# Attention stacks filled from the part tiles in SBUF, the key slots issued after the band's load, and six expert units in other places

## The chip, the cores and the metric

One core of a Trainium2 chip runs the whole program in one launch. The metric is device time in microseconds (us), the median of several runs. The engines are TensorE (PE), VectorE (DVE), ScalarE (ACT), GpSimd (POOL) and SyncE (SP), which here only issues DMAs.

## The reference, cut to what matters

Eight batches of 384 tokens (256 mixed, 128 looked up), 256 wide, go through three stages: an attention-free mix, an attention with a relative band, and eight experts of which every token uses a weighted few.

```python
h = concatenate([tok(x), W_E[x_txt] * 16], axis=1)
xn = layernorm(h)
q, k, v = xn @ Wq * 0.25, xn @ Wk, xn @ Wv      # 16 heads of 16
scores = q @ k.T + band(q @ emb_rel_k.T)        # 9 diagonals, |i - j| <= 4
p = softmax(scores)
h = h + (p @ v + diagonals(p) @ emb_rel_v) @ Wo + bo
x2 = layernorm(h)
h = h + sum(w[e] * (silu(x2 @ Wg[e]) * (x2 @ Wu[e])) @ Wd[e] for e in range(8))
```

## The kernel before

The batches run one after the other. While a batch `b` goes through mix and attention, the experts of batch `b - 1` are cut into 48 units, which fill places where TensorE would wait. A unit is a gate (six matmuls of 384 columns), an up (the same), or a down product in two parts (token tiles 0 and 1, then tile 2). Their order is fixed (L319): gate and up of the next two hidden tiles stand around the two down parts of each expert. `schedule` (L333) writes one list of steps, and every engine runs its share in that order. After a step, `fill(n)` takes the next `n` units; what VectorE owes for a unit (`hidden`, the product of silu and up; `accumulate`, the weighted sum of a down part) is put in the list just ahead of the next unit or at a flush. The numbers of units stand in FILL_MIX, FILL_MAXIMA, FILL_NEGATE and FILL_OUT (L80 to L88). The first batch has no units, and a last pass has only units.

The queries and keys are projected as fp32 (`project_qk`), each split into three bf16 parts (ScalarE makes the first, VectorE the second and third from the rest), and the parts are stacked so that one bf16 matmul of 128 rows forms the whole score: `q_st` and `k_st` have 16 dimensions times eight slots in their partitions, two slots for the negated maximum and six for parts. Slot n lies in partitions 2 + n, 10 + n, ... 122 + n, sixteen rows of 12,288 bytes. Q_PART and K_PART say which part goes into which slot: part 0 into three, part 1 into two, part 2 into one.

Before the change the six part tiles (128 partitions of 1,536 bytes) go to DRAM (`part_out`, L566), and each slot is loaded from there (`stack`, L571). SP's order in `project_rel` (L562) is: four parts out as they get ready, the relative logits out (L584), two parts out, zeros for the maximum's slots, six query slots, the load of the relative band back with shifted rows (`band_t`, L600, 1632 KB), six key slots, then the relative logits again in fp32 for the second band and its load (L610, L619).

Then come 24 items of `maxima` (L773): one score product and a band added by a second matmul, whose row maxima VectorE takes (L1233). The first waits for all slots. `band_h`, the band turned by head, is written over the part tiles; so ScalarE and VectorE wait until the parts are out. `negate` (L808) transposes and negates the maxima of half the heads; on TensorE it waits for all accumulates of the down parts in the list so far, since it shares a PSUM bank with part 1 of a down product, and the next part 1 first waits in `negated` (L820). After 24 items of `attend` (scores again, transposed; band; exp) and `values`, the outputs are turned, normalised, joined with the relative values (FILL_OUT's four steps), and the next batch starts with `residual` (L888), which waits for the last accumulate.

```python
            for name, n in FILL_MIX:
                ...
                fill(n)
...
            steps.append(("negate", 1, dict(seen)))
            owed[:] = [("negated", 1)]
            fill(FILL_NEGATE)
```

Of the kernel before, what the change touches and what calls it, by code (L numbers as in the profile page):

```python
# [81 lines left out]
            ("norm_stats", 2), ("router_pick", 1), ("turn_norm", 2), ("project_qk", 0),  # L82
            ("project_rel", 1), ("project_v", 14)]
# [3 lines left out]
FILL_NEGATE = 3  # L87
FILL_OUT = [("turn_outputs", 3), ("turn_attn", 6), ("turn_weights", 1), ("rel_values", 1)]  # L88
# [17 lines left out]
def fusion_block(nc, a, out):  # L106
# [14 lines left out]
    with ctx:  # L121
# [63 lines left out]
        def zone(start, *dims, rows=P):  # L185
# [3 lines left out]
            if len(dims) > 1:  # L189
# [9 lines left out]
        qf, kf = zone(2304, KT, T), zone(3072, KT, T)  # L199
        rest = zone(4928, KT, T)  # L200
        rel_log = zone(3840, TT, RJ)
        parts = [Z[:, at:at + KT * T // 2].bitcast(BF16).rearrange("p (m t) -> p m t", m=KT)
                 for at in range(0, 6 * KT * T // 2, KT * T // 2)]
# [18 lines left out]
        rel_log_b = Z[:, 4272:4272 + TT * RJ // 2].bitcast(BF16).rearrange("p (i r) -> p i r", i=TT)  # L222
# [16 lines left out]
        d_parts = nc.dram_tensor("d_parts", [6, P, KT, T], BF16, kind="Internal").ap()  # L239
# [38 lines left out]
        q_out, k_out = sig("q_out", 3, 16), sig("k_out", 3, 16)  # L278
        stacked = sig("stacked", 2 * SLOTS + 1, 16)
# [173 lines left out]
        def _(sp):  # L453
# [108 lines left out]
            def project_rel(b):  # L562
# [3 lines left out]
                def part_out(n, done, k, out):  # L566
                    sp.wait_ge(done.sem, done.at(b, k))
                    sp.dma_start(d_parts[n], parts[n]
                                 ).then_inc(out.sem, 16)

                def stack(st, base, order):  # L571
                    for n in range(SLOTS):
                        sp.dma_start(  # L573
                            st[NEG + n:P:G8].rearrange("p h t -> p (h t)"),
                            d_parts[base + order[n]].rearrange("(d g) m t -> d (g m t)", d=AD)
                        ).then_inc(stacked.sem, 16)

                part_out(0, proj_act, 3, q_out)
                part_out(1, split, 2, q_out)
                part_out(2, split, 3, q_out)  # L580
                part_out(3, proj_act, 6, k_out)
# [5 lines left out]
                part_out(4, split, 5, k_out)  # L587
                part_out(5, split, 6, k_out)

                if later(b):  # L590
                    sp.wait_ge(sc_pe.sem, sc_pe.at(b - 1, ITEMS))
                else:
                    sp.wait_ge(pool_consts, 8)
                sp.dma_start(q_st[0:NEG], d_zero).then_inc(stacked.sem, 16)
                sp.wait_ge(q_out.sem, q_out.at(b, 3))
                stack(q_st, 0, Q_PART)

                sp.wait_ge(proj_pe.sem, proj_pe.at(b, 10))
# [4 lines left out]

                sp.wait_ge(k_out.sem, k_out.at(b, 3))
                stack(k_st, 3, K_PART)
# [58 lines left out]
        def _(pe):  # L664
# [108 lines left out]
            def maxima(b, n):  # L773
                if n == 0:
                    if not later(b):
                        pe.wait_ge(pool_consts, 8)
                    pe.wait_ge(stacked.sem, stacked.at(b, 2 * SLOTS + 1))
                    pe.wait_ge(v_done.sem, v_done.at(b, TT))
                    pe.wait_ge(proj_act.sem, proj_act.at(b, 9))
# [180 lines left out]
        def _(act):  # L960
# [54 lines left out]
            def maxima(b, n):  # L1015

                if n == 0:
                    act.wait_ge(band_t_in.sem, band_t_in.at(b, 1))
                    act.wait_ge(k_out.sem, k_out.at(b, 3))
# [71 lines left out]
        def _(dve):  # L1091
# [131 lines left out]
            def maxima(b, n):  # L1223
                if n == 0:
                    dve.wait_ge(band_t_in.sem, band_t_in.at(b, 1))
                    dve.wait_ge(k_out.sem, k_out.at(b, 3))
                    for h in range(2):
                        dve.tensor_copy(band_h[:, :, h], band_t[:, :, :, h]).then_inc(band_first.sem, 1)
# [326 lines left out]
```

## Time and profile before

| what | us |
|---|---|
| median of 3 runs | 1241.84 |
| lowest, highest | 1238.32, 1251.61 |
| span of the profiled execution, first to last instruction | 1241.0 |
| TensorE busy in the span | 1023.4 |
| VectorE busy | 751.7 |
| ScalarE busy | 451.2 |

The profile is one execution of the program. Its whole time beside the span is not recorded. A row of a timeline gives the start in us from the span's start, the length, the engine (SPq is SP's queue: the length there is that of issuing), the line, what is written from what, the count, and in brackets the idle time before it and what ended it. Rows of TensorE overlap a little, as matmuls are pipelined and their ends are modelled. PEclk is TensorE's granted clock, 1.00 for 2.4 GHz and 0.50 for 1.2 GHz.

### The profile page before, as it was taken

What the parts mean: (1) busy time and instruction counts of PE and PEld (TensorE: products, weight loads), DVE (VectorE), ACT (ScalarE), POOL (GpSimd) and SP (SyncE); (2) the same over time, 40 slices, a digit from 0 to 9 for tenths busy, and PEclk for the clock granted to TensorE, in tenths of its full rate; (3) what the DMA queues carried; (4) which work ended last, traced back from release to release, by engine and by line L of the source; (5) the groups of instructions that cost most, each with busy time, mean ns of one, the idle gap of its engine ahead of it and who ended that gap; (6) DMA issues with size and microseconds to landing.
All of it is one profiled execution on the core that took longest, in us unless ns stands there. A gap on an engine that the chain in (4) does not pass through costs nothing.

```text
span 1241.0 us, 16784 instructions
## 1 busy us (share of the span) xinstructions
PE 1023.4 (82%) x5668; PEld 745.0 (60%) x5668; DVE 751.7 (61%) x1605; ACT 451.2 (36%) x651; POOL 242.6 (20%) x262
## 2 busy tenths in 40 slices
PE   5446689879898898878898798888898888987798
PEld 4221378628785477636786287745786277762687
DVE  5466364865568556774648655675658746486443
ACT  1134313472235522453134723355124631247211
POOL 4258120040200311031200402013200312004000
PEclk9677799989999999999999999999999899998899
DMA  5394206302081203602062111802044020620100
GB/s 159 120 232 145 40 5 177 62 10 57 6 211 30 39 18 89 148 10 52 4 180 59 31 34 35 202 10 39 18 146 92 10 52 5 180 60 14 40 1 13
DMA packets 96962, 87.87 MB, mean 71 GB/s; under 512 B 67281, under 2 KB 85074, under 8 KB 95090
## 3 DMA queue, kind: packets, MB, share of 16 engines
q1 hardware_dynamic: 96524, 86.24, 28.2%
q0 software_dynamic: 384, 1.05, 0.3%
q8 instruction: 17, 0.28, 0.1%
q14 instruction: 37, 0.30, 0.1%
HBM read 60.35 MB, written 26.92 MB: 70 GB/s over the span
## 4 chain that ended last, share of the span: by engine, by line
PE 34%; issue 23%; DVE 19%; DMA 9%; SPq 5%; ACT 5%; POOL 4%; POOLq 0%; DVEq 0%; ACTq 0%
PE S L924 10%; DMA k_st<-d_parts 6%; DVE maxima L1233 5%; PE S L945 5%; SPq L573 4%; PE S L855 4%; PE S L838 4%; DVE S L1254 3%; PE S L790 3%; PE S L750 3%; ACT scratch L1045 3%; DVE res L1387 2%; PE S L666 1%; DMA txt_row<-in_L_txt_W_E,txt_idx 1%; DMA w_d<-in_L_ffn_Wg 1%
## 5 line engine op out<-in xcount | busy, mean ns | idle before, releaser
L1506 POOL TENSOR_TENSOR bands<-scratch,one 64x432 f32<-64x432 f32 x128 | 119.2, 931 | 529.0 <-ACT scratch L1045 523.4
L1082 ACT ACTIVATE silu<-S 128x384 f32<-128x384 f32 x128 | 62.9, 491 | 371.4 <-PE S L924 260.2
L1233 DVE TENSOR_REDUCE maxima<-S 128x2 f32<-128x768 f32 x192 | 172.7, 951 | 27.3 <-PE S L798 26.2
L945 PE MATMUL S<-w_d,hT 128*128 128x256 f32 x768 | 182.7, 382 | 1.5 <-DVE hT L1375 0.7
L1254 DVE TENSOR_TENSOR S<-S,bands 64x144 f32<-64x144 f32 x384 | 154.4, 402 | 48.1 <-PE S L838 37.5
L1045 ACT ACTIVATE scratch<-S 128x768 f32<-128x768 f32 x192 | 155.4, 811 | 60.4 <-DVE S L1254 45.1
L790 PE MATMUL S<-k_st,q_st 128*128 128x384 bf16 x384 | 102.7, 334 | 65.3 <-DVE maxima L1233 37.1
L945 PEld LDWEIGHTS S<-w_d,hT 128*128 128x128 f32 x768 | 142.4, 190 | 21.7 <-issue 2.3
L1375 DVE TENSOR_TENSOR hT<-silu,S 128x384 f32<-128x384 f32 x128 | 70.7, 552 | 118.6 <-PE S L924 96.9
L838 PE MATMUL S<-q_st,k_st 128*128 128x384 bf16 x384 | 99.9, 360 | 41.7 <-ACT scratch L1045 37.9
L838 PEld LDWEIGHTS S<-q_st,k_st 128*128 128x128 bf16 x384 | 25.8, 100 | 135.3 <-ACT scratch L1045 99.4
L790 PEld LDWEIGHTS S<-k_st,q_st 128*128 128x128 bf16 x384 | 37.6, 98 | 113.8 <-DVE maxima L1233 55.4
L1387 DVE SCALAR_TENSOR_TENSOR res<-S,wgt,res 128x256 f32<-128x256 f32 x168 | 75.4, 479 | 39.3 <-PE S L945 39.1
L1023 ACT ACTIVATE scratch<-scratch 128x816 bf16<-128x816 bf16 x56 | 92.6, 1699 | 15.4 <-DMA scratch<-d_band_t 15.4
L855 PE MATMUL S<-scratch,v_one 128*17 128x384 f32 x768 | 86.2, 534 | 12.4 <-ACT scratch L1045 12.3
L924 PE MATMUL S<-x_hi,wu_hi 128*128 128x384 f32 x256 | 72.3, 364 | 23.5 <-DVE hT L1375 23.5
L798 PE MATMUL S<-scratch,ident_b 128*128 128x132 bf16 (+1 forms) x384 | 85.8, 224 | 0.0
L924 PE MATMUL S<-x_hi,wg_hi 128*128 128x384 f32 x256 | 78.4, 387 | 0.0
L666 PE MATMUL S<-ident,scratch 128*128 128x128 f32 (+1 forms) x196 | 30.2, 294 | 45.3 <-DVE scratch L1127 28.4
L924 PE MATMUL S<-x_hi,wg_lo 128*128 128x384 f32 x256 | 66.7, 342 | 0.0
L924 PE MATMUL S<-x_lo,wg_hi 128*128 128x384 f32 x256 | 66.7, 342 | 0.0
L924 PE MATMUL S<-x_lo,wu_hi 128*128 128x384 f32 x256 | 66.6, 342 | 0.0
(167 smaller groups left out, 1510.7 us busy)
## 6 DMA issues: line engine op xcount, KB each, us to landing
bands<-d_band_s SPq DMA_DIRECT2D x16, 864.0 KB, 8.8
scratch<-d_band_t SPq DMA_DIRECT2D x8, 1632.0 KB, 8.2
d_parts<-scratch SPq DMA_DIRECT2D x48, 192.0 KB, 1.9
q_st<-d_parts SPq DMA_DIRECT2D x48, 192.0 KB
k_st<-d_parts SPq DMA_DIRECT2D x48, 192.0 KB
d_band_w<-bands SPq DMA_DIRECT2D x32, 240.0 KB, 3.8
out<-scratch SPq DMA_DIRECT2D x8, 384.0 KB, 2.6
x_in<-in_x SPq DMA_DIRECT2D x8, 256.0 KB, 3.3
```

The costliest lines, as they stand in the source:

```text
L790: pe.matmul(S[:, bank, PAD:PAD + T], q_st[:, h, i * P:(i + 1) * P], k_st[:, h, :], start=True, stop=False, skip_group_check=True)
L798: mm = pe.matmul(S[rows, bank, at + w0:at + w1], ident_b[rows, rows], band_h[rows, i, h, w0:w1], start=False, stop=True, skip_group_check= ...
L838: mm = pe.matmul(S[:, 2 * (n % 3) + l, PAD:PAD + T], k_st[:, h, i * P:(i + 1) * P], q_st[:, h, :], start=True, stop=True)
L855: mm = pe.matmul(S[32 * l:32 * l + VC, 6 + g % 2, 0:T], v_one[:, i, h, :], p_t[:, h % PTS, i, :], start=(i == VALUE_TILES[0]), stop=(i == ...
L924: mm = pe.matmul(dst[:, 0:T], ws[:, e, k, m * P:(m + 1) * P], xs[:, k, :], start=(j == 0), stop=(j == 3 * KT - 1))
L945: mm = pe.matmul(D[:, i // 2, (i % 2) * E:(i % 2 + 1) * E], hT[:, (FT * e + m) % 3, i * P:(i + 1) * P], w_d[:, e, m, :], start=(m == 0), s ...
L1023: nc.scalar.activation(band_h[:, :, heads], band_t[:, :, :, heads].rearrange("p i w h -> p i h w"), ACT.Copy).then_inc(band_turned.sem, 1)
L1045: nc.scalar.activation(dst, S[:, c0:c0 + 2, PAD:PAD + T], ACT.Exp).then_inc(exp_done.sem, 1)
L1233: dve.tensor_reduce(dst, S[:, c0:c0 + 2, PAD:PAD + T], AX, ALU.max).then_inc(max_done.sem, 1)
L1254: dve.tensor_tensor(win, win, band, ALU.add).then_inc(sc_add.sem, 1)
L1387: dve.scalar_tensor_tensor((out_st if last else res)[:, i], D[:, i // 2, (i % 2) * E:(i % 2 + 1) * E], wgt[:, i, e:e + 1], res[:, i], ALU. ...
L1506: nc.gpsimd.tensor_tensor(bands[rows, :, :, 2 * pair:2 * pair + 2].rearrange("p i w h -> p h i w"), win, one[rows].unsqueeze(2).unsqueeze( ...
```

## The change

The slots are copied from the part tiles in SBUF directly; the buffer in DRAM goes, and with it six copies out per batch; the twelve loads become copies from SBUF to SBUF. The first query slots go as soon as part 0 is made, the others as their part is; they no longer wait for all three. The key slots go after the band's load, as before, but all their waits stand behind it. The band's load waits for VectorE's last value add in place of TensorE's last value product. The part tiles of the keys move out of the place of `band_h`; the fp32 queries and keys and the logits move accordingly. TensorE waits on two counts in place of one. Six units leave `project_v` (14 to 8): two go to `router_pick`, one to `turn_norm`, one behind the second `negate`, two to `rel_values`.

```diff
-            ("norm_stats", 2), ("router_pick", 1), ("turn_norm", 2), ("project_qk", 0),
-            ("project_rel", 1), ("project_v", 14)]
+            ("norm_stats", 2), ("router_pick", 3), ("turn_norm", 3), ("project_qk", 0),
+            ("project_rel", 1), ("project_v", 8)]
-FILL_NEGATE = 3
-FILL_OUT = [("turn_outputs", 3), ("turn_attn", 6), ("turn_weights", 1), ("rel_values", 1)]
+FILL_NEGATE = 4
+FILL_OUT = [("turn_outputs", 3), ("turn_attn", 6), ("turn_weights", 1), ("rel_values", 3)]
...
-        qf, kf = zone(2304, KT, T), zone(3072, KT, T)
+        qf, kf = zone(1152, KT, T), zone(1920, KT, T)
-        rel_log = zone(3840, TT, RJ)
+        rel_log = zone(4416, TT, RJ)
-                 for at in range(0, 6 * KT * T // 2, KT * T // 2)]
+                 for base in (0, 3264) for at in range(base, base + 3 * KT * T // 2, KT * T // 2)]
...
-                part_out(0, proj_act, 3, q_out)
-                part_out(1, split, 2, q_out)
-                part_out(2, split, 3, q_out)
-                part_out(3, proj_act, 6, k_out)
+                def stack(st, base, order, part, done, k, into):
+
+                    sp.wait_ge(done.sem, done.at(b, k))
+                    for n in range(SLOTS):
+                        if order[n] == part:
+                            sp.dma_start(
+                                st[NEG + n:P:G8].rearrange("p h t -> p (h t)"),
+                                parts[base + part].rearrange("p m t -> p (m t)")
+                            ).then_inc(into.sem, 16)
...
+                sp.dma_start(q_st[0:NEG], d_zero).then_inc(q_stacked.sem, 16)
+                stack(q_st, 0, Q_PART, 0, proj_act, 3, q_stacked)
+                stack(q_st, 0, Q_PART, 1, split, 2, q_stacked)
+                stack(q_st, 0, Q_PART, 2, split, 3, q_stacked)
+
                 sp.wait_ge(proj_act.sem, proj_act.at(b, 10))
...
-                part_out(4, split, 5, k_out)
-                part_out(5, split, 6, k_out)
...
-                sp.wait_ge(q_out.sem, q_out.at(b, 3))
-                stack(q_st, 0, Q_PART)
-                sp.wait_ge(proj_pe.sem, proj_pe.at(b, 10))
+                sp.wait_ge(v_done.sem, v_done.at(b, TT))
                 sp.wait_ge(rel_t_out.sem, rel_t_out.at(b, P // BT))
                 sp.dma_start(band_t.rearrange("p i w h -> p i (w h)"),
...
-                sp.wait_ge(k_out.sem, k_out.at(b, 3))
-                stack(k_st, 3, K_PART)
+                stack(k_st, 3, K_PART, 0, proj_act, 6, k_stacked)
+                stack(k_st, 3, K_PART, 1, split, 5, k_stacked)
+                stack(k_st, 3, K_PART, 2, split, 6, k_stacked)
...
-                    pe.wait_ge(stacked.sem, stacked.at(b, 2 * SLOTS + 1))
+                    pe.wait_ge(q_stacked.sem, q_stacked.at(b, SLOTS + 1))
+                    pe.wait_ge(k_stacked.sem, k_stacked.at(b, SLOTS))
...
                     act.wait_ge(band_t_in.sem, band_t_in.at(b, 1))
-                    act.wait_ge(k_out.sem, k_out.at(b, 3))
+                    act.wait_ge(q_stacked.sem, q_stacked.at(b, SLOTS + 1))
+                    act.wait_ge(split.sem, split.at(b, 6))
...
                     dve.wait_ge(band_t_in.sem, band_t_in.at(b, 1))
-                    dve.wait_ge(k_out.sem, k_out.at(b, 3))
+                    dve.wait_ge(q_stacked.sem, q_stacked.at(b, SLOTS + 1))
```

## Rows read from the trace of the kernel before

**Rows 1.** Waits of all engines: engine line, awaited; us in total, times, longest

```profile
PE S L790 <- DMA k_st<-d_parts: 28.1, 8, 18.3
```

**Rows 2.** Timeline of PE, 475 to 507 us: start, us, line, out<-in xcount [idle before]

```profile
475.79 0.88 PE L666 MATMUL S<-ident,scratch 128*128 128x128 f32 x6 [2.05 <-DVE scratch L1127]
...
478.61 2.74 PE L750 MATMUL S<-scratch,w_q 128*128 128x384 f32 x8
...
488.70 0.71 PE L924 MATMUL S<-x_hi,wu_hi 128*128 128x384 f32 x2
...
492.34 0.70 PE L924 MATMUL S<-x_hi,wg_hi 128*128 128x384 f32 x2
...
496.75 2.75 PE L945 MATMUL S<-w_d,hT 128*128 128x256 f32 x12
...
501.45 0.52 PE L924 MATMUL S<-x_hi,wg_hi 128*128 128x384 f32 x2
...
506.50 0.33 PE L790 MATMUL S<-k_st,q_st 128*128 128x384 bf16 x1 [1.05 <-DMA k_st<-d_parts]
```

**Rows 3.** Timeline of DVE, 474 to 489 us

```profile
474.68 1.05 DVE L1127 TENSOR_SCALAR scratch<-hid,mv,rstd 128x256 f32<-128x256 f32 x3
475.65 0.48 DVE L1387 SCALAR_TENSOR_TENSOR res<-S,wgt,res 128x256 f32<-128x256 f32 x1
...
488.48 1.08 DVE L1218 TENSOR_TENSOR v_one<-S,bv_all 128x256 f32<-128x256 f32 x3
```

**Rows 4.** Timeline of SP's queue, 482 to 493 us

```profile
482.87 3.37 SPq L568 DMA_DIRECT2D d_parts<-scratch  x4
486.59 0.37 SPq L584 DMA_DIRECT2D d_band_t<-scratch  x1
...
488.97 3.68 SPq L573 DMA_DIRECT2D q_st<-d_parts  x6
492.78 0.50 SPq L600 DMA_DIRECT2D scratch<-d_band_t  x1
```

**Rows 5.** Windows of 4 us: PE, PEld, DVE, ACT, POOL busy, PEclk, DMA share, GB/s

```profile
496.00:500.00 4.00, 4.00 (x22) 3.69 (x21) 1.87 (x4) 0.39 (x1) 0.00 (x0) 1.00 1.09 425
500.00:504.00 4.00, 4.00 (x25) 3.95 (x24) 0.77 (x3) 1.78 (x3) 0.00 (x0) 1.00 1.01 218
...
512.00:516.00 4.00, 3.39 (x24) 2.50 (x25) 3.45 (x5) 1.77 (x2) 0.00 (x0) 1.00 1.02 209
```

**Rows 6.** Windows of 1 us in the first batch (columns as rows 5)

```profile
56.00:57.00 1.00, 0.21 (x1) 0.00 (x0) 1.00 (x4) 0.00 (x0) 0.00 (x0) 1.00 0.76 246
...
59.00:60.00 1.00, 0.00 (x0) 0.00 (x0) 0.00 (x0) 0.00 (x0) 0.00 (x0) 0.50 1.24 307
...
74.00:75.00 1.00, 0.52 (x3) 0.38 (x4) 0.00 (x0) 1.00 (x1) 0.00 (x0) 0.50 1.09 342
...
79.00:80.00 1.00, 1.00 (x8) 0.49 (x6) 0.85 (x2) 0.00 (x0) 1.00 (x1) 0.78 1.32 231
```

**Rows 7.** Timeline of all engines, 533 to 541 us

```profile
534.05 0.49 PE L666 MATMUL S<-ident,maxima 128*8 128x128 f32 x3 [0.19 <-DVE maxima L1233]
...
535.17 0.55 DVE L1238 SCALAR_TENSOR_TENSOR neg_max<-S,neg_max 8x384 bf16<-8x384 f32 x1 [0.66 <-ACT neg_max L1032]
...
536.14 1.28 ACT L1045 ACT_TABLE_LOAD   x1
...
538.21 0.81 PE L838 MATMUL S<-q_st,k_st 128*128 128x384 bf16 x4
...
540.18 0.81 ACT L1045 ACTIVATE scratch<-S 128x768 f32<-128x768 f32 x1 [2.76 <-DVE S L1254]
```

**Rows 8.** Timeline of PE, 578 to 586 us

```profile
582.16 1.03 PE L945 MATMUL S<-w_d,hT 128*128 128x256 f32 x4
584.22 2.00 PE L895 MATMUL S<-w_o,scratch 128*128 128x256 f32 x8 [1.03 <-DVE scratch L1387]
```

**Rows 9.** Page, part 5: groups of instructions: busy, mean ns, idle before and releaser

```profile
L1375 DVE TENSOR_TENSOR hT<-silu,S 128x384 f32<-128x384 f32 x128 | 70.7, 552 | 118.6 <-PE S L924 96.9
```

More of the change, by code:

```diff
@@ L220, in fusion_block @@
         emb_v_rows, half_head = zone(7656, AD, rows=HJ), zone(7672, HH, rows=HJ)
-        rel_log_b = Z[:, 4272:4272 + TT * RJ // 2].bitcast(BF16).rearrange("p (i r) -> p i r", i=TT)
+        rel_log_b = Z[:, 2688:2688 + TT * RJ // 2].bitcast(BF16).rearrange("p (i r) -> p i r", i=TT)
         BAND_AT = ZF - TT * ROWB // 2
@@ L236, in fusion_block @@
         REL_BANKS = (O, S[:, 2])
-        d_parts = nc.dram_tensor("d_parts", [6, P, KT, T], BF16, kind="Internal").ap()
         d_zero = nc.dram_tensor("d_zero", [2, AH, T], BF16, kind="Internal").ap()
@@ L277, in fusion_block @@
         split = sig("split", 6)
-        q_out, k_out = sig("q_out", 3, 16), sig("k_out", 3, 16)
-        stacked = sig("stacked", 2 * SLOTS + 1, 16)
+        q_stacked, k_stacked = sig("q_stacked", SLOTS + 1, 16), sig("k_stacked", SLOTS, 16)
         rel_t_out, rel_s_out = sig("rel_t_out", P // BT, 16), sig("rel_s_out", TT, 16)
@@ L564, in project_rel @@
                     sp.wait_ge(zeroed, N_ZERO * 16)
-                def part_out(n, done, k, out):
+                def stack(st, base, order, part, done, k, into):
                     sp.wait_ge(done.sem, done.at(b, k))
-                    sp.dma_start(d_parts[n], parts[n]
-                                 ).then_inc(out.sem, 16)
-                def stack(st, base, order):
                     for n in range(SLOTS):
[L573 to L576, printed above, removed]
-                part_out(0, proj_act, 3, q_out)
-                part_out(1, split, 2, q_out)
-                part_out(2, split, 3, q_out)
-                part_out(3, proj_act, 6, k_out)
+                        if order[n] == part:
[3 more added lines that the diff above has]
+                            ).then_inc(into.sem, 16)
+                if later(b):
+                    sp.wait_ge(sc_pe.sem, sc_pe.at(b - 1, ITEMS))
+                else:
+                    sp.wait_ge(pool_consts, 8)
+                sp.dma_start(q_st[0:NEG], d_zero).then_inc(q_stacked.sem, 16)
+                stack(q_st, 0, Q_PART, 0, proj_act, 3, q_stacked)
+                stack(q_st, 0, Q_PART, 1, split, 2, q_stacked)
+                stack(q_st, 0, Q_PART, 2, split, 3, q_stacked)
                 sp.wait_ge(proj_act.sem, proj_act.at(b, 10))
@@ L586, in project_rel @@
                         rel_log_b[c * BT:(c + 1) * BT]).then_inc(rel_t_out.sem, 16)
-                part_out(4, split, 5, k_out)
-                part_out(5, split, 6, k_out)
[L590 to L594, printed above, removed]
-                sp.wait_ge(q_out.sem, q_out.at(b, 3))
-                stack(q_st, 0, Q_PART)
-                sp.wait_ge(proj_pe.sem, proj_pe.at(b, 10))
+                sp.wait_ge(v_done.sem, v_done.at(b, TT))
                 sp.wait_ge(rel_t_out.sem, rel_t_out.at(b, P // BT))
```

## The prediction

> **What bounds the kernel now.** I read the waits of all engines first, then the timelines of TensorE, SyncE, VectorE and ScalarE through the fourth of eight batches (the next begins at 584.2 us), then windows of DMA traffic. All times below are places in that batch. Where the slots are late, TensorE waits: 28.1 us in all, of which one wait in the first batch, which has no expert units, is 18.3 [rows 1]. In a later batch it is about one microsecond: the fourteen units after project_v begin at 488.70, and the first maxima product starts at 506.50 after 1.05 us of idleness that the last key slot ends [rows 2]. So the change can't gain its cover back as such. Those units must be done somewhere. A unit that leaves this place is a gain only if the slots are there earlier by as much, and only if TensorE is idle where the unit goes.
>
> One free place is plain: 2.05 us of idleness ahead of the transposes at 475.79, while VectorE finishes the norm [rows 2]. I found no other among the four.
>
> **The change part by part.**
>
> *Front: three units more ahead of project_qk.* After the change the three units at router_pick are the second down half of expert 0, gate 3 and up 3; at turn_norm they are gate 4, up 4 and the first down half of expert 1. Today's are one and two. Eight units (four gates or ups, a down pair, two more) last from 492.34 to 501.45, 9.1 us; a down pair is 2.75 long with its overlap [rows 2]. That makes 1.1 us for a gate or up, 1.75 for a first down half, 0.8 for a second. The two added at router_pick (2.2) just fill the 2.05 idle: I cost them at nothing. But one accumulate (0.48), which today stands behind the norm on VectorE, now stands ahead of it, as the fill flushes it [rows 3]: the transposes come 0.47 later. The first down half then stands between gate 4, up 4 and project_qk, with no idleness to take it: 1.75. project_qk starts 2.2 us later, at 480.8 instead of 478.61 [rows 2].
>
> *The chain to the slots.* Today, from the first query slot issue (488.97) to TensorE's start (506.50) 17.5 us pass [rows 2, 4]. In them go six query slots, the band and six key slots, one after the other. The band, over 128 partitions, moves at 425 GB/s; the key slots, 16 partitions each, at 218; a load into 64 partitions at a time at 209 [rows 5]. Twice 6 x 196.6 KB at 218 is 10.8 us, the band (1632 KB, 1.67 MB) at 425 is 3.9; 2.8 us are latency at both ends. The pair of halved rates says that the rate goes with the partitions written, not with the piece or the source. The slots' destinations stay the same 16, so I keep 218 for a copy from SBUF. No row shows such a copy: on the fast side it may go at the band's 425 (2.8 us for six), on the slow side at the 209 of the narrow load (5.6).
>
> The Trainium skill, "SBUF — State Buffer", section "Door 1: The DMA port swizzle", says that a transfer's rate depends on how many of sixteen ports its partitions reach, and that partitions 32 apart share one. Sixteen rows eight apart then reach eight ports, an estimated 218 GB/s by its 27.2 per port; by that rule a source in SBUF does not make a slot faster.
>
> New order, in today's times, project_qk's shift left out. Query part 0 is ready when SyncE issues its copy today, 482.87; its three slots can go then, the others follow as the splits finish, all issued by 486.6, so that six slots of data end at about 482.9 + 1 + 5.4 = 489.3. The relative logits leave at 486.6 as today [rows 4], but behind those slots in the queue: landed about 490.4 (491.7 if all 2.8 of latency count). The band now waits for VectorE's last value add: today's three end at 488.48 + 1.08 = 489.56, and with two accumulates in place of one product ahead of them it is 489.9 [rows 3]. I take 490.4 for the band's issue, today 492.78 [rows 4]; bounds 489.9 and 491.7. What is queued behind that wait on SyncE is all six key slots, which were ready at about 488. From the issue: 3.9 + 5.4 + 2.8 = 12.1, so TensorE could start at 502.5; with 2.2 of shift 504.7 against 506.50: 1.8 us earlier (bounds 4.8 earlier, with 489.9 and 425 GB/s, and 0.4 later, with 491.7 and 209). The six part copies that go (their issue, their landing) are in this already; so is ScalarE's and VectorE's new wait for the query slots, over ten microseconds ahead of need.
>
> *The cover.* Eight units from about 490.6 (project_v shifts by 2.2, and the unit ahead of it is a 0.8 in place of a 1.1) end at 499.7. TensorE then idles 5.0 us, where it idled 1.05. In the first batch, silent since 56.2, its granted clock was half (1.2 of 2.4 GHz) at 59 to 60, and came back between 79 and 80 though it had worked since 74.5 [rows 6]. If that happens here, the first 4.7 us of the maxima run at 1.2 GHz and lose up to 2.3; with 5.0 us of silence only the last part may be slow, and VectorE paces some of it. Bounds 0 and 2.3, I take 1.0.
>
> *The middle, from the first maxima product to the first exponential: 2.4 us longer.* The groups inside the 24 maxima hold the same kinds of units as before in another order. Their last unit changes from up 11 to the first down half of expert 4; what that adds, an accumulate less at the start gives back. Then `negate` on TensorE waits for every accumulate of the down halves seen so far (its `seen` counts nine): two accumulates after that half, 1.0. The first unit of the fill of four is expert 4's second half, and ahead of it stands `negated`: it waits for VectorE's sum, which ends 1.67 us after the transposes start (534.05 to 535.17 + 0.55), where today a gate follows at once [rows 7]: 1.45 after the transposes' own 0.24. The four units then last as long as today's three (0.8 + 3.3 against 2.2 + 1.75). The scores start 2.6 later. ScalarE's silu of gate 12 and the table load of 1.28 now fall behind that start, but its first exponential came 1.97 after the start anyway (538.21, 540.18) [rows 7], so 2.4 to 2.6 stay. Bounds 1.2 (VectorE hides half) and 2.6.
>
> *The end: 2.8 us longer.* From the turned outputs to the next batch's residual TensorE is busy but for the last 1.03 us (584.22), which VectorE's last accumulate ends [rows 8]. Two units more lie there, up 12 and the first half of expert 5: 1.1 + 1.75. The last idleness stays, as the last down half is still the last unit. A further wait appears, for the product of up 15 (0.55 on VectorE [rows 9]) between up 15 and its down half, and a silu table load lies later. Against that goes a little overlap: 2.8, bounds 2.2 and 3.1.
>
> **Sum.** Later batch: -1.8 + 1.0 + 2.4 + 2.8 = +4.4 us, seven times: +30.8. First batch, no units: the same chain without the 2.2, 4.0 earlier. Together +27. The profile's span of 1241.0 becomes 1268; what lies around the span is not recorded, and the median of the runs is 0.8 above it, so 1269.
>
> **The rivals.**
>
> A, *the slots come at full rate.* Place: the copies into q_st and k_st. If a copy within SBUF goes at 425 GB/s, TensorE starts 4.8 us earlier, idles 2 us, the clock holds, and a later batch is -4.8 + 2.4 + 2.8 = +0.4; the first is 6.8 earlier: 1241.8 + 2.8 - 6.8 = 1238, not slower. It decides from about 300 GB/s on, where the start comes 4 us earlier. For it: no row has SBUF on both sides, and the part copies out of SBUF have pieces of the same 1.5 KB. Against it: both narrow destinations go at half of what the wide one gets [rows 5].
>
> The Trainium skill, "DMA: Bandwidth & Descriptors", section "Where 436 GB/s comes from", says that between two places in SBUF the fabric's 435 GB/s binds. By that rule it is rival A; the rows on narrow destinations speak against it.
>
> B, *the moved units are hidden where they go.* Place: negate and the end. If VectorE and ScalarE, not TensorE, pace both, the 2.4 and 2.8 vanish: -0.8 seven times and -4.0: 1232. For it: the last step of the end waits for VectorE. Against: there is no other idleness between the units there [rows 8].
>
> C, *the idle stretch costs more:* narrow rate, late relative logits, the full loss by the clock. +0.4 + 2.3 + 2.6 + 3.1 = 8.4 a batch: about 1299.
>
> That the change does not do what it says: six part copies do go, and the slots have another source; only if the whole chain were bound by the band alone would nothing move, and the rates of the slots [rows 5] exclude that.
>
> **How the numbers follow.** Forecast 0.57, A 0.25, B 0.10, C 0.08. The forecast's own range is 1253 to 1285 (its bounds on the start, clock and middle, not all at once). One per cent, about what a measurement of this kernel can tell from no change, is 12 us. Slower by more: C and nearly all of the forecast, 0.60. Within: 0.05 of the forecast, 0.16 of A, half of B: 0.26. Faster: A's far end, where half of the middle is hidden too, and half of B: 0.14. The range reaches from A's time to a little above the forecast's: 1236 to 1290.
>
> **What would show it.** Right: key slots at 210 to 225 GB/s; the first maxima product waiting 4 to 6 us on k_st per batch; TensorE at half clock in the first maxima; a wait of about 1.4 us ahead of expert 4's second half, on VectorE's negated maxima; residual 2.8 us later after the last values; idleness at router_pick gone. Wrong: slots at 300 GB/s or more, a wait under 2 us there, or no stall in negate.

## The result, and the profile after the change

The changed kernel takes 1303.15 us, median of four runs (1301.75 to 1306.18), against 1242.88 for the kernel before beside it: a ratio of 1.047, interval 1.042 to 1.052. It is slower, as forecast, but by 60 us where I forecast 27, and outside the range given. The profiled execution has a span of 1301.8 us, before 1241.0.

To see where, I cut each of the seven batches that have expert units at the same places of the program, counted from the start of the residual ahead of it, and took the mean over the seven (each number is the start of the first instruction of that line on TensorE; for the band it is the issue on SyncE):

| us after the residual | before | after | e1 | e3 | e4 | e5 | e7 |
|---|---|---|---|---|---|---|---|
| project_qk | 38.47 | 40.60 | 38.43 | 38.32 | 40.39 | 41.18 | 40.35 |
| band's load issued | 52.80 | 52.92 | 50.86 | 50.83 | 52.64 | 53.51 | 52.62 |
| first maxima product | 66.75 | 66.12 | 65.19 | 64.10 | 66.00 | 66.67 | 65.62 |
| transposes of the second negate | 94.27 | 97.22 | 92.70 | 91.62 | 97.13 | 97.83 | 95.08 |
| first score product | 98.44 | 103.73 | 96.86 | 95.78 | 102.35 | 101.33 | 101.61 |
| outputs turned | 126.93 | 131.55 | 124.15 | 123.50 | 129.48 | 128.31 | 129.10 |
| next residual | 144.87 | 153.67 | 142.08 | 141.43 | 147.41 | 150.44 | 151.23 |

(e1 to e7 are experiments, below.) A batch is 8.80 us longer, seven of them 61.6; the first batch, without units, is 0.9 shorter. Together 60.7, and the spans differ by 60.8. The rows that follow are of the kernel after, and again of the fourth batch, whose residual starts at 456.0.

The wait that stood at 28.1 [rows 1] has doubled, and TensorE's timeline shows it as 6.51 us of idleness ahead of one product, where 1.05 stood [rows 2]. The idleness of 2.05 ahead of the transposes is down to 0.30, and a down half (the eight matmuls at 495.69) stands ahead of project_qk.

```profile
PE S L781 <- DMA k_st<-scratch: 61.2, 8, 16.7
```

Timeline of TensorE, 489 to 524 us:

```profile
492.86 0.87 PE L656 MATMUL S<-ident,scratch 128*128 128x128 f32 x6 [0.30 <-DVE scratch L1119]
...
495.69 1.89 PE L936 MATMUL S<-w_d,hT 128*128 128x256 f32 x8
497.42 2.74 PE L740 MATMUL S<-scratch,w_q 128*128 128x384 f32 x8
...
523.09 0.50 PE L781 MATMUL S<-k_st,q_st 128*128 128x384 bf16 x1 [6.51 <-DMA k_st<-scratch]
```

On VectorE three accumulates now stand ahead of the norm; the one that [rows 3] shows stood behind it.

```profile
490.57 1.27 DVE L1379 SCALAR_TENSOR_TENSOR res<-S,wgt,res 128x256 f32<-128x256 f32 x3
491.76 1.05 DVE L1119 TENSOR_SCALAR scratch<-hid,mv,rstd 128x256 f32<-128x256 f32 x3
```

SyncE's queue shows the new order: query slots ahead of the relative logits, then band and key slots. From the band's issue to the first product 13.5 us pass (523.09 less 509.61), where [rows 2, 4] had 13.7.

```profile
501.68 3.82 SPq L569 DMA_DIRECT2D q_st<-scratch  x6
505.61 0.54 SPq L585 DMA_DIRECT2D d_band_t<-scratch  x1
509.61 0.36 SPq L590 DMA_DIRECT2D scratch<-d_band_t  x1
510.09 3.84 SPq L569 DMA_DIRECT2D k_st<-scratch  x6
```

Windows of the same stretch, then of the negate in the batch before (columns as rows 5: PE, PEld, DVE, ACT, POOL busy, PEclk, DMA share, GB/s). The band starts at 65 and 174 GB/s and reaches 392; the key slots move at 215 to 243. By the sizes of the pieces in the trace, 37 of the 144 GB/s at 521 to 522 are the last of the slots; nearly all of the rest, and all of the 36 in the next row, are the fp32 relative logits. The granted clock falls to 0.50 while TensorE waits and is still there after the product at 523.09. The last three rows are the other place: a short stall, then a clock of 0.50 for about three microseconds.

```profile
510.00:511.00 1.00, 1.00 (x7) 1.00 (x6) 0.42 (x1) 0.14 (x1) 0.00 (x0) 1.00 0.51 65
511.00:512.00 1.00, 1.00 (x7) 0.97 (x7) 0.03 (x1) 0.35 (x1) 0.00 (x0) 1.00 0.66 174
...
513.00:514.00 1.00, 1.00 (x6) 0.89 (x5) 0.36 (x1) 0.00 (x0) 0.00 (x0) 1.00 1.01 392
...
517.00:518.00 1.00, 0.00 (x0) 0.00 (x0) 0.41 (x1) 0.34 (x1) 0.00 (x0) 1.00 1.12 227
518.00:519.00 1.00, 0.00 (x0) 0.00 (x0) 1.00 (x2) 1.00 (x1) 0.00 (x0) 1.00 1.09 215
519.00:520.00 1.00, 0.00 (x0) 0.00 (x0) 0.27 (x1) 0.32 (x1) 0.00 (x0) 1.00 1.10 243
...
521.00:522.00 1.00, 0.00 (x0) 0.00 (x0) 0.00 (x0) 0.00 (x0) 0.00 (x0) 0.50 1.42 144
522.00:523.00 1.00, 0.00 (x0) 0.00 (x0) 0.00 (x0) 0.00 (x0) 0.00 (x0) 0.50 0.45 36
...
524.00:526.00 2.00, 2.00 (x10) 1.66 (x8) 1.83 (x3) 0.00 (x0) 0.00 (x0) 0.50 0.00 0
526.00:528.00 2.00, 2.00 (x12) 1.56 (x11) 0.94 (x2) 0.94 (x2) 0.00 (x0) 0.78 0.60 152
...
398.00:400.00 2.00, 0.49 (x3) 0.18 (x3) 0.82 (x2) 0.48 (x1) 0.00 (x0) 1.00 0.00 0
...
402.00:404.00 2.00, 2.00 (x7) 1.86 (x6) 0.48 (x1) 0.00 (x0) 0.00 (x0) 0.50 0.17 20
404.00:406.00 2.00, 2.00 (x13) 2.00 (x13) 0.45 (x1) 0.49 (x1) 0.00 (x0) 1.00 0.49 117
```

Timeline of all engines, 552 to 560 us, the answer to [rows 7]. Both stalls of the prediction are there: TensorE waits 0.97 for the accumulates (552.79), and then 1.23 for VectorE's negated maxima (554.85) with expert 4's second half queued behind them.

```profile
552.79 0.88 DVE L1379 SCALAR_TENSOR_TENSOR res<-S,wgt,res 128x256 f32<-128x256 f32 x2 [0.30 <-PE S L936]
553.72 0.49 PE L656 MATMUL S<-ident,maxima 128*8 128x128 f32 x3 [0.97 <-DVE res L1379]
554.85 0.55 DVE L1230 SCALAR_TENSOR_TENSOR neg_max<-S,neg_max 8x384 bf16<-8x384 f32 x1 [1.18 <-ACT neg_max L1024]
555.45 1.13 PE L936 MATMUL S<-w_d,hT 128*128 128x256 f32 x4 [1.23 <-DVE neg_max L1230]
...
559.59 1.15 PE L829 MATMUL S<-q_st,k_st 128*128 128x384 bf16 x6
```

Timeline of TensorE, 583 to 613 us, the answer to [rows 8]. Where one wait of 1.03 stood there are four: for ScalarE's silu, for VectorE's weights, for VectorE's product of up 15, and the old one, now 0.59.

```profile
595.51 0.62 PE L915 MATMUL S<-x_hi,wg_hi 128*128 128x384 f32 x2 [0.33 <-ACT silu L1074]
...
600.87 0.85 PE L656 MATMUL S<-ident,scratch 128*72 128x128 f32 x6 [0.40 <-DVE scratch L1266]
...
605.90 2.85 PE L936 MATMUL S<-w_d,hT 128*128 128x256 f32 x12 [0.78 <-DVE hT L1367]
609.35 2.86 PE L886 MATMUL S<-w_o,scratch 128*128 128x256 f32 x12 [0.59 <-DVE scratch L1379]
```

### The profile page after: what moved, and what is told of

Its sections match the earlier page's. It is cut to its first block, busy times and chain, and to the rows that moved or that the text cites. A ratio compares the mean times of both kernels' runs of the same rounds, so it can differ in the third digit from the quotient of the medians.

```text
span 1301.8 us, 16766 instructions
## 1 busy us (share of the span) xinstructions
PE 1049.3 (81%) x5668; PEld 759.4 (58%) x5668; DVE 749.4 (58%) x1605; ACT 449.2 (35%) x651; POOL 242.2 (19%) x262
## 3 DMA queue, kind: packets, MB, share of 16 engines
q0 software_dynamic: 384, 1.05, 0.3%
## 4 chain that ended last, share of the span: by engine, by line
PE 38%; issue 23%; DVE 14%; DMA 11%; ACT 7%; POOL 4%; SPq 2%; POOLq 0%; ACTq 0%; DVEq 0%
PE S L915 11%; PE S L936 8%; DMA k_st<-scratch 5%; PE S L846 4%; DVE maxima L1225 4%; PE S L829 3%; PE S L781 3%; ACT scratch L1037 3%; PE S L740 3%; DMA d_band_t<-scratch 3%; SPq L569 2%; DVE S L1246 2%; PE S L656 1%; DMA txt_row<-in_L_txt_W_E,txt_idx 1%; DVE res L1379 1%
## 5 line engine op out<-in xcount | busy, mean ns | idle before, releaser
L781 PE MATMUL S<-k_st,q_st 128*128 128x384 bf16 x384 | 109.6, 351 | 96.4 <-DMA k_st<-scratch 61.2
L846 PE MATMUL S<-scratch,v_one 128*17 128x384 f32 x768 | 85.6, 531 | 12.4 <-ACT scratch L1037 12.3
L789 PE MATMUL S<-scratch,ident_b 128*128 128x132 bf16 (+1 forms) x384 | 89.0, 232 | 0.0
L915 PE MATMUL S<-x_hi,wg_hi 128*128 128x384 f32 x256 | 83.0, 407 | 2.3 <-ACT silu L1074 2.3
L915 PE MATMUL S<-x_lo,wg_hi 128*128 128x384 f32 x256 | 70.2, 357 | 0.0
L1405 POOL TENSOR_TENSOR rstd<-mv,eps 128x3 f32<-128x3 f32 (+1 forms) x24 | 4.6, 194 | 335.4 <-DVE mv L1113 335.4
```

The source lines that it names most:

```text
L781: pe.matmul(S[:, bank, PAD:PAD + T], q_st[:, h, i * P:(i + 1) * P], k_st[:, h, :], start=True, stop=False, skip_group_check=True)
L789: mm = pe.matmul(S[rows, bank, at + w0:at + w1], ident_b[rows, rows], band_h[rows, i, h, w0:w1], start=False, stop=True, skip_group_check= ...
L846: mm = pe.matmul(S[32 * l:32 * l + VC, 6 + g % 2, 0:T], v_one[:, i, h, :], p_t[:, h % PTS, i, :], start=(i == VALUE_TILES[0]), stop=(i == ...
L915: mm = pe.matmul(dst[:, 0:T], ws[:, e, k, m * P:(m + 1) * P], xs[:, k, :], start=(j == 0), stop=(j == 3 * KT - 1))
```

## The experiments

Theory after the result: the new path of the slots is a small gain, and all of the loss is what the moved units leave or bring: idleness and a low clock ahead of the maxima, two stalls at the negate, and units and waits at the end. Rival: the SBUF copies and the longer wait for the relative logits make the slots late, and the units are a consequence only.

### e1 and e2: the two halves of the change

e1 is the kernel after with the old numbers of units; e2 is the kernel before with the new ones.

```diff
-            ("norm_stats", 2), ("router_pick", 3), ("turn_norm", 3), ("project_qk", 0),
-            ("project_rel", 1), ("project_v", 8)]
+            ("norm_stats", 2), ("router_pick", 1), ("turn_norm", 2), ("project_qk", 0),
+            ("project_rel", 1), ("project_v", 14)]
-FILL_NEGATE = 4
-FILL_OUT = [("turn_outputs", 3), ("turn_attn", 6), ("turn_weights", 1), ("rel_values", 3)]
+FILL_NEGATE = 3
+FILL_OUT = [("turn_outputs", 3), ("turn_attn", 6), ("turn_weights", 1), ("rel_values", 1)]
```

> The slots' new path alone, with the unit counts of the kernel before (1, 2 and 14; 3; 1). Theory: the path is no loss; the loss is in the moved units. With fourteen units after project_v the first maxima product starts when they end, at about 65.4 us after the batch's residual, where it was 66.75 before: 1.3 us less in each of seven batches and 1.5 in the first, 1232 us (1226 to 1238). Rival: copies within SBUF, or the waits behind the band's load, cost the time: 1275 us or more.

> The moved units alone, with the slots through DRAM as before. Theory: project_qk 2.1 later, slots 28.3 us behind it instead of 25.5, so the first maxima product is 2.8 later than in the changed kernel and everything behind it costs the same: 1303 + 7 x 2.8 = 1322 us (1312 to 1335). Rival, the loss is in the slots' path: back near 1243.

e1 measured 1225.55 us, 0.987 (0.982 to 0.992) of the kernel before; e2 1318.96, 1.062 (1.057 to 1.067). The rival falls: the new path by itself is faster, the moved units by themselves are slower, and the two numbers nearly add (-16.3 and +77.2 make 60.9; the whole change is 60.3). In e1 the wait for the key slots is left in the first batch alone:

```profile
PE S L781 <- DMA k_st<-scratch: 16.3, 1, 16.3
```

e1 is a little faster than the range that I gave for it. By the table, it gains 1.6 us a batch up to the first maxima product and 1.2 between the first score and the turned outputs; the second I had not expected. There the kernel before has a stretch at half clock that I passed over when I predicted; in five of its seven batches e1 has none, and takes 26.9 us where before takes 28.0 to 29.3. The first fence is of before, the second of e1 (windows, columns as rows 5), about the same distance behind the first score:

```profile
542.00:544.00 2.00, 1.28 (x6) 0.26 (x5) 1.88 (x5) 1.90 (x3) 1.06 (x2) 0.91 0.00 0
544.00:546.00 2.00, 1.96 (x12) 0.29 (x10) 1.84 (x6) 1.90 (x3) 1.34 (x2) 0.50 0.00 0
```

```profile
534.00:536.00 2.00, 1.24 (x6) 0.34 (x6) 1.84 (x6) 1.86 (x3) 0.92 (x1) 1.00 0.00 0
536.00:538.00 2.00, 1.64 (x14) 0.36 (x12) 1.84 (x6) 1.88 (x3) 1.33 (x2) 1.00 0.00 0
```

### e3, e8 and e12: only the units that have a free place

Two units go to router_pick, none elsewhere: e3 on the kernel after, e8 on the kernel before; e12 is e3 once more.

```diff
-            ("norm_stats", 2), ("router_pick", 3), ("turn_norm", 3), ("project_qk", 0),
-            ("project_rel", 1), ("project_v", 8)]
+            ("norm_stats", 2), ("router_pick", 3), ("turn_norm", 2), ("project_qk", 0),
+            ("project_rel", 1), ("project_v", 12)]
-FILL_NEGATE = 4
-FILL_OUT = [("turn_outputs", 3), ("turn_attn", 6), ("turn_weights", 1), ("rel_values", 3)]
+FILL_NEGATE = 3
+FILL_OUT = [("turn_outputs", 3), ("turn_attn", 6), ("turn_weights", 1), ("rel_values", 1)]
```

> The slots' new path, and only two units moved: from project_v (14 to 12) to router_pick (1 to 3), where TensorE idled 2 us. Theory: project_qk 0.5 later, the slots 25.5 behind it, first maxima product at 64.5 us after the residual, 2.2 less than before; all behind it as before: 1226 us (1218 to 1234), less than with the old counts. Rival, the place is not free or twelve units are not enough cover: as with the old counts or more.

> The kernel before, slots through DRAM, with two units from project_v (14 to 12) to router_pick (1 to 3). Theory: the slots come 28.3 us after a project_qk that is 0.5 later, so the units saved are waited away: 1246 us (1241 to 1252). Rival, the free place alone gives the gain: 1228.

> The kernel of e3_free_place once more, beside e10_late_logits on one chip: 1222 us (1218 to 1226), 0.985 of the kernel before.

e3 measured 1221.93 us, 0.986 (0.981 to 0.990), e12 1221.18, 0.984 (0.983 to 0.986): faster than both kernels, though against e1 the intervals overlap. e8 measured 1249.95, 1.009 (1.006 to 1.011): the same two units, with the slots as late as before, make TensorE wait more (42.0 us for the key slots, was 28.1). Its first maxima product is no later than before (66.57 us after the residual, before 66.75); the loss stands behind it. In all seven batches of e8 the granted clock is at 0.50 for three to six microseconds of the maxima, where before has 1.00 throughout, and from the first maxima product to the second transposes e8 takes 29.29 us, before 27.52. So the two units cost 9.5 us where the slots are late, and where they are earlier their move to an idle place costs nothing; that it gains there (e3 against e1, 3.6 us) is not shown. In undisturbed batches project_qk starts 0.35 later in e3 than before, and 2.20 later after the change: the two units at router_pick cost next to nothing, and the third at turn_norm, a first down half, costs 1.85.

### e4 and e5: the end and the negate

e4 takes the two units at rel_values back to project_v, e5 the one behind the second negate.

```diff
-            ("project_rel", 1), ("project_v", 8)]
+            ("project_rel", 1), ("project_v", 10)]
-FILL_OUT = [("turn_outputs", 3), ("turn_attn", 6), ("turn_weights", 1), ("rel_values", 3)]
+FILL_OUT = [("turn_outputs", 3), ("turn_attn", 6), ("turn_weights", 1), ("rel_values", 1)]
```

```diff
-            ("project_rel", 1), ("project_v", 8)]
+            ("project_rel", 1), ("project_v", 9)]
-FILL_NEGATE = 4
+FILL_NEGATE = 3
```

> The changed kernel with the two units at rel_values back behind project_v (8 to 10). By the order of units this also puts both halves of expert 4's down product ahead of the second negate, so that neither its accumulate nor the negated maxima are waited for there. Theory: end 4.2 us shorter, first maxima product at the same time (slots), from there to the scores 34.9 instead of 37.6, 0.7 back in the scores: about 6 less per batch, 1260 us (1250 to 1272). Rival, the slots' path is the loss: 1295 or more.

> The changed kernel with one unit from the second negate (4 to 3) back behind project_v (8 to 9). Expert 4's second down half then comes before negate, and nothing waits for the negated maxima ahead of the scores; its accumulate is still waited for. Theory: the wait of 1.2 to 1.5 us at the negated maxima goes, the accumulate wait halves, and the unit lies under the slots' wait (1.1): 3 us per batch, 1282 us (1275 to 1292). Rival, these waits are beside the path and only the unit counts: 1.1 per batch, 1295.

e4 measured 1263.10 us, 1.016 (1.011 to 1.020), e5 1281.68, 1.033 (1.030 to 1.037). In e4 the stretch from the turned outputs to the residual is 17.93 us, as before the change (17.94), where the kernel after has 22.12: the end is 4.2 a batch. Most of the rest of e4's gain is at the negate, where by the order of the units both halves of expert 4 now come first: 5.22 us to the scores instead of 6.51. In e5 the stretch from the second transposes to the scores is 3.50 instead of 6.51, and its end stays at 22.13: the fourth unit, with its stall and the low clock behind it, is 3.0 a batch. The wait for the accumulates stays in e5, as its last unit ahead is a down half as well (timeline of TensorE, e5):

```profile
545.27 1.08 PE L936 MATMUL S<-w_d,hT 128*128 128x256 f32 x4
547.72 0.49 PE L656 MATMUL S<-ident,maxima 128*8 128x128 f32 x3 [1.37 <-DVE res L1379]
```

### e7: the price of the low clock ahead of the maxima

Twelve needless products keep TensorE at work while it waits.

```diff
                 if n == 0:
                     if not later(b):
                         pe.wait_ge(pool_consts, 8)
-                    pe.wait_ge(q_stacked.sem, q_stacked.at(b, SLOTS + 1))
-                    pe.wait_ge(k_stacked.sem, k_stacked.at(b, SLOTS))
                     pe.wait_ge(v_done.sem, v_done.at(b, TT))
                     pe.wait_ge(proj_act.sem, proj_act.at(b, 9))
+                    if later(b):
+                        for _ in range(12):
+                            pe.matmul(S[:, 2, 0:E], w_o[:, 0, 0:P], w_o[:, 1, :], start=True, stop=True)
+                    pe.wait_ge(q_stacked.sem, q_stacked.at(b, SLOTS + 1))
+                    pe.wait_ge(k_stacked.sem, k_stacked.at(b, SLOTS))
```

> The changed kernel with twelve needless matmuls in the idle time ahead of the first maxima product, in the batches with units. Theory: the granted clock stays at 2.4 GHz, the first product is no earlier (66.1 us after the residual), but from it to the second negate 2.2 us of the 3.6 extra go: 1288 us (1280 to 1293). Rival, those 3.6 are waits and unit kinds: 1300 or more.

It measured 1290.81 us, 1.041 (1.037 to 1.046), 12 less than the kernel after. The windows around its first product (519.46) show the granted clock at 1.00 throughout:

```profile
518.00:520.00 2.00, 1.08 (x8) 0.56 (x7) 0.00 (x0) 0.00 (x0) 0.00 (x0) 1.00 1.01 93
520.00:522.00 2.00, 2.00 (x16) 1.44 (x13) 1.89 (x3) 0.00 (x0) 0.00 (x0) 1.00 0.09 9
```

From the first maxima product to the second transposes it takes 29.46 us, the kernel after 31.10, the kernel before 27.52. So the clock costs 1.64 a batch in the maxima, and 1.94 of the lengthening there has another cause. The fourth batch shows it: from the first maxima product to the second transposes TensorE is busy 23.90 us in e7 and 22.81 before (1.09 more), and idle 5.56 and 4.74 (0.82 more); both have the clock at 1.00.

### e6 and e9: wider slots, and what short products do to the clock

e6 copies each slot to 112 partitions in place of 16, with pieces of the same size, to see whether the rate goes with the partitions written. The stacks then hold no scores: both score products (that of the maxima too, as in e9 below) read 16 rows alone, and an eighth of the slots' bytes is left out.

```diff
-                                st[NEG + n:P:G8].rearrange("p h t -> p (h t)"),
-                                parts[base + part].rearrange("p m t -> p (m t)")
+                                st[2 * G8:P, 2 * n:2 * n + 2].rearrange("p h t -> p (h t)"),
+                                parts[base + part][2 * G8:P].rearrange("p m t -> p (m t)")
...
-                    mm = pe.matmul(S[:, 2 * (n % 3) + l, PAD:PAD + T], k_st[:, h, i * P:(i + 1) * P],
-                                   q_st[:, h, :], start=True, stop=True)
+                    mm = pe.matmul(S[:, 2 * (n % 3) + l, PAD:PAD + T], k_st[0:2 * G8, h, i * P:(i + 1) * P],
+                                   q_st[0:2 * G8, h, :], start=True, stop=True)
```

> The changed kernel with every slot written to 112 partitions of 1.5 KB instead of 16 of 12 KB: the stacks hold no scores (the score products read sixteen rows only), and an eighth of the slot bytes is left out. Theory: the rate goes with the partitions written; key slots at 350 GB/s or more instead of 220, first maxima product 2.5 us earlier, and less half clock behind it: 4 us per batch, 1275 us (1265 to 1285). Rival, the rate is set by the source in SBUF or by its pieces of 1.5 KB: slots still near 220, 1295 or more.

It measured 1523.60 us, 1.229 (1.224 to 1.234), and its time says nothing on the slots. Its rates do: 342 and 290 GB/s for the key slots (windows of e6; the third row, 258, has the first of the fp32 logits in it too), and the first maxima product comes 10.9 us behind the band's issue instead of 13.2, part of which is the eighth of the bytes left out.

```profile
768.00:769.00 1.00, 1.00 (x6) 0.68 (x4) 0.06 (x1) 0.48 (x1) 0.00 (x0) 1.00 1.10 342
769.00:770.00 1.00, 0.01 (x1) 0.00 (x0) 1.00 (x2) 1.00 (x1) 0.00 (x0) 1.00 1.08 290
770.00:771.00 1.00, 0.00 (x0) 0.00 (x0) 0.61 (x1) 0.67 (x1) 0.00 (x0) 1.00 1.13 258
...
788.00:794.00 6.00, 6.00 (x18) 2.34 (x17) 3.66 (x5) 0.00 (x0) 0.00 (x0) 0.50 0.00 0
```

The last row is why the time ran away: TensorE is busy all the time by the profile, which models the ends of matmuls, and the granted clock stays at 0.50. In e6 a wait of 3.4 us also stands ahead of the maxima, so e9 tries the short products alone, in e3, where TensorE waits under one microsecond there.

```diff
-                    pe.matmul(S[:, bank, PAD:PAD + T], q_st[:, h, i * P:(i + 1) * P],
-                              k_st[:, h, :], start=True, stop=False, skip_group_check=True)
+                    pe.matmul(S[:, bank, PAD:PAD + T], q_st[0:2 * G8, h, i * P:(i + 1) * P],
+                              k_st[0:2 * G8, h, :], start=True, stop=False, skip_group_check=True)
```

> The kernel of e3_free_place, with the score products of the maxima over 16 of the 128 rows of the stacks (the rest of each score is left out there; the scores of the second pass are whole). Theory: in e6_wide_slots it was the short products that held TensorE's clock at half, not the idle stretch ahead of them. Then the granted clock falls to 0.50 here too, though TensorE idles under 1 us ahead of the first maxima product: first maxima product to second transposes 52 to 54 us instead of 27.5, about 26 more in seven batches and 10 in the first, 1410 us (1380 to 1440). Rival: the idle stretch took the clock there and the short products are innocent: 1222 us (1215 to 1235), clock 1.00 through the maxima.

It measured 1350.27 us, 1.088 (1.085 to 1.091). The rival (1222) falls; my size was too large: 45.3 us from the first maxima product to the second transposes as a mean, not 52 to 54. The seven batches differ, 38.0 to 49.3, as the clock is at 0.50 for 15 to 47 us of it. The windows of e9, of the fourth batch, show the clock at 1.00 for the first seven microseconds of the maxima (from 695.4), with TensorE busy but for 0.2 us, and then down:

```profile
697.00:700.00 3.00, 3.00 (x16) 1.94 (x15) 2.98 (x6) 0.00 (x0) 0.00 (x0) 1.00 0.37 75
700.00:703.00 3.00, 2.80 (x14) 1.35 (x14) 2.23 (x4) 2.89 (x3) 0.00 (x0) 0.96 1.05 227
703.00:706.00 3.00, 3.00 (x10) 1.78 (x9) 0.90 (x1) 0.73 (x1) 0.00 (x0) 0.50 1.03 215
```

### e10 and e11: do the fp32 logits hold the last slots up?

SyncE waits for the key slots before it issues the fp32 relative logits, in e3 (e10) and in the kernel after (e11).

```diff
+                sp.wait_ge(k_stacked.sem, k_stacked.at(b, SLOTS))
                 for i in range(TT):
                     sp.dma_start(
                         dram(d_band_s, LEAD + (i * P) * (ROW + AH) - WIN * ROW + WIN * AH,
```

> The kernel of e3_free_place, but SyncE waits for the key slots before it issues the fp32 relative logits. Theory: of the 13.2 us from the band's issue to the first maxima product where I forecast 12.1, about 0.9 is the fp32 logits (thousands of pieces under 512 bytes) that share the DMA engines with the last key slots. Then the slots land 0.9 earlier, TensorE's wait of 0.8 after the last unit goes, and the second band is still in time: 0.8 less in seven batches, 1216 us (1213 to 1219). Rival: the slots' last two us are their own landing, no sharing: same time as e12_free_again within 0.2 per cent, 1222.

> The kernel after, but SyncE waits for the key slots before it issues the fp32 relative logits. The same two theories in the place where TensorE idles 6.5 us: sharing gives the first maxima product 0.9 us earlier after the band's issue (12.3 instead of 13.2) in all eight batches and 1296 us (1292 to 1299); landing alone gives 13.2 as before and 1303.

e10 measured 1219.33 us, 0.982 (0.980 to 0.984), which can't be told from e12; e11 1301.94, 1.050 (1.048 to 1.052), which can't be told from the kernel after. From the band's issue to the first product e10 takes 13.13 us, e12 13.22, e11 13.22. The theory of sharing falls. The windows of e10 show the rate of the last slots going down with nothing issued behind them (the logits' issue came at 496.43):

```profile
493.00:494.00 1.00, 1.00 (x8) 1.00 (x7) 0.00 (x0) 0.72 (x2) 0.00 (x0) 1.00 1.10 254
494.00:495.00 1.00, 1.00 (x7) 0.90 (x6) 0.61 (x2) 1.00 (x1) 0.00 (x0) 1.00 0.88 164
495.00:496.00 1.00, 1.00 (x5) 0.57 (x3) 1.00 (x2) 0.38 (x1) 0.00 (x0) 1.00 0.13 28
```

## Why the sign came out and the size did not

Per later batch, by the steps of the prediction (their sum is the 4.4 forecast and the 8.80 measured):

| step | forecast | measured |
|---|---|---|
| front, to project_qk | +2.2 | +2.13 |
| project_qk to the first maxima product | -4.0 | -2.76 |
| clock in the maxima | +1.0 | +1.64 |
| the rest from there to the second transposes | +1.0 | +1.94 |
| second transposes to the scores | +1.4 | +2.34 |
| scores to turned outputs | 0 | -0.67 |
| end | +2.8 | +4.18 |

**What held.** The direction, and that it comes from the units (e1, e2). The front, to a tenth, with the free 2.05 us taken at next to no cost (e3). The two stalls at the negate, where and on what I put them. The key slots at the narrow rate: 215 to 243 GB/s with SBUF on both sides, and 290 to 342 once they are spread over 112 partitions (e6), so the rate goes with the partitions written, and rival A has no ground. By the 27.2 GB/s per port of the Trainium skill, "SBUF — State Buffer", section "Door 1: The DMA port swizzle", rows eight apart have an estimated 218, and the trace agrees (215 to 243). The 435 that the Trainium skill, "DMA: Bandwidth & Descriptors", section "Where 436 GB/s comes from", gives between two places in SBUF is not seen here: no window of the slots shown passes 342. Rival B is gone too: 4.2 of the end return when its units leave (e4), 3.0 at the negate (e5).

**The step that failed is the cost of the moved units in the middle and at the end.** The middle (the rest of the maxima and the way to the scores) is 4.28 us longer, where I gave 1.2 to 2.6 (0.6 of it is a fall of the clock that I had at nothing), and the end 4.18, where I gave 2.2 to 3.1. The start and the clock in the maxima stayed within their bounds, but on the bad side of what I took. So five terms missed to the same side, and I had taken the range from terms that would not all miss at once. Two of the five share a cause: slots that come later leave TensorE idle for longer, and an idle TensorE is where the low clock followed. For the others the runs show causes of their own.

*The slot chain.* I added up 3.9 us for the band, 5.4 for the key slots and 2.8 of latency: 12.1 from the band's issue to TensorE's start. It is 13.2. The DMA pieces in the trace of the kernel after, as a mean over the seven batches, say where: the band's first piece starts 1.0 behind the issue, its pieces take 5.9, the last slot piece ends 5.1 behind them, and TensorE starts 1.2 later. So the band is the term that was too small, by 2.0, and the other two were too large, by 0.3 and 0.6. The 425 GB/s that I took for it [rows 5] stand in a window that leaves out the slow start and takes in the first key slots. Why the band starts slowly stays open; sharing with the fp32 logits at the end is excluded (e10, e11). The band's issue waits for the relative logits to land, as I took, but came 12.3 after project_qk and not 11.8. That is 1.6 of the miss; the other way, before's mean over seven batches is 0.4 longer here than the fourth batch on which I forecast. So the start moved 0.6 us earlier, not 1.8, and the idleness is 6.4 us a batch, not 5.0. The late bound of the start was added up wrongly, too: 491.7 + 3.9 + 5.6 + 2.8 + 2.2 is 506.2, 0.3 earlier than 506.50 and not 0.4 later.

*The clock, twice.* In the maxima it cost 1.64 (e7) where I had put 1.0 between 0 and 2.3. And I had none at the negate: in three of the seven batches the two stalls there are followed by some three microseconds at 0.50, and the stretch to the scores is 7.3 to 7.5 us instead of 5.8 to 5.9. The four undisturbed batches are 1.7 above before, near the 1.4 forecast; the clock adds the other 0.6 of the mean. e7 shows the same two lengths, in partly other batches (7.4 in three, 5.9 in four); what decides which is not settled.

*The units within the maxima.* I took the nine units there for the same kinds in another order, and let an accumulate less give back what the new last one adds. They are not the same kinds. Before, their down parts are the second half of expert 3 and the pair of expert 4, 16 matmuls; after, they are the pair of expert 3 and the first half of expert 4, 20 matmuls. A first half in place of a second is 1.75 for 0.8 by the prediction's own prices, and TensorE is busy 1.09 longer (e7). VectorE has an accumulate less (five for six) but a product more (four for three), and gives nothing back. The wait ahead of the transposes is 0.97, as forecast, but 0.19 stood there before [rows 7]: 0.78 of the 0.82 more that TensorE idles. Together that is the 1.94, within 0.1.

*The end.* In the fourth batch TensorE is busy 20.01 us there where it was 16.77: two units are 3.24, not 2.85. And I set the new waits off against "a little overlap": they are 0.33, 0.40 and 0.78 (before, the last of these was 0.12), and the last idleness is down from 1.03 to 0.59. TensorE idles 0.94 more, and the two make the 4.18.

*The first batch.* I gave it the whole chain, 4.0. Its band left 1.25 earlier (59.54 for 60.79) and its maxima began 1.5 earlier, of which 0.9 was left at the next residual.

Rival C, 1299, was nearest in time and in kind, at 0.08. Its clock, 2.3, is about what the two places cost together. Its late start did not come, and what it lacked were the 1.1 at the end and the 1.0 in the middle. So its closeness is in part luck; with the late bound added up rightly it is 7.7 a batch, about 1293.

The 0.67 gained between the scores and the turned outputs was not tried, and its cause stays open. The clock falls there in both kernels: it is at 0.50 for about three microseconds in four batches of before and for twice that in three, and in six and one of after. That is part of the gain at most, as the batches with one such fall take 28.0 to 28.1 us before and 27.4 to 27.9 after.

## What to carry to other kernels

Work taken out from under a wait can pay only where the wait shrinks by as much and the new place is idle: price both, as e8 (two units, late slots, 1250 us), e3 (the same two, earlier slots, 1222) and the six of the change (1303) show. When a unit is put next to a cross-engine step, add up what each engine then owes ahead of that step; here the places at the negate and the end each brought waits of their own, 0.3 to 1.2 us. Count what each group of units holds after a shift in their order: the nine units inside the maxima had a first half in place of a second. And where terms rest on the same cause, as the late slots and the low clock here, add their bad ends together before giving a range.

## What the runs showed of the hardware that I had not expected

With score products that use 16 of the 128 rows, TensorE's granted clock fell to 0.50 while the engine was busy, and in the fourth batch stayed there until the maxima were over (e9: 703 to 742, busy 3.00 of every 3.00 us by the profile, which models the ends of matmuls; e6 likewise). In the other batches of e9 it falls as well, in some with a short return to 1.00. The same stretch of e12, with all 128 rows, shows 1.00 throughout, and takes 27.5 us where e9 takes 45.3, both as means. A clock of 0.50 thus need not mean idleness.

Copies within SBUF of 196.6 KB into 16 rows move at 215 to 243 GB/s, and of 172 KB into 112 rows at 290 to 342, with the same pieces.
